# Dummy identity transposes on TensorE: twelve instead of ten at its head, four more ahead of the first scores, and runs of twelve in six later places

**Profile.** How to read it: one execution, slowest core, us unless ns; L and a number is a source line. 1 busy time by engine, 2 the same in 40 slices (tenths; PEclk the granted TensorE clock), 3 DMA queues, 4 the chain that set the end, 5 groups by cost and what they waited for, 6 DMA issues and landing times.

```text
span 409.1 us, 6797 instructions
## 1 busy us (share of the span) xinstructions
PE 356.7 (87%) x2124; PEld 284.2 (69%) x2124; DVE 286.0 (70%) x698; ACT 188.4 (46%) x355; POOL 70.7 (17%) x151
## 2 busy tenths in 40 slices
PE   4999999999999999788989998878986496668994
PEld 3576867778888888555868997755864365646873
DVE  2613543626312216799997999597999999999955
ACT  1354344522357623233438655414546354743492
POOL 3010000070000007271222211542000012000010
PEclk9999999999999999999999999969998889686999
DMA  7872799886998853276898987640535011080201
GB/s 234 282 223 102 244 351 305 290 295 188 291 316 279 261 182 108 97 232 215 271 275 242 329 287 241 211 144 10 171 106 195 6 39 34 16 249 0 73 26 53
DMA packets 70811, 76.41 MB, mean 187 GB/s; under 512 B 5356, under 2 KB 69496, under 8 KB 70776
## 3 DMA queue, kind: packets, MB, share of 16 engines
q1 hardware_dynamic: 65912, 67.80, 52.1%
q0 software_dynamic: 1536, 4.20, 3.0%
q10 hardware_dynamic: 3328, 3.97, 2.9%
HBM read 66.91 MB, written 9.04 MB: 186 GB/s over the span
## 4 chain that ended last, share of the span: by engine, by line
PE 46%; DVE 25%; DMA 9%; issue 9%; SPq 5%; POOL 3%; ACT 2%; ACTq 0%; POOLq 0%; DVEq 0%
PE S L943 12%; PE A L970 9%; PE GU L1026 9%; DVE cand_h L1309 4%; PE O L1036 4%; DVE fold L1321 4%; PE T L957 3%; DVE cand_l L1316 3%; PE A L974 3%; DMA xg<-xs 3%; DMA wg_ring<-Wu 2%; DMA yg<-ys,idx_u 2%; DVE fold L1326 2%; SPq L543 2%; DVE row L1345 2%
## 5 line engine op out<-in xcount | busy, mean ns | idle before, releaser
L1026 PEld LDWEIGHTS GU<-xgT,wg_ring 128*128 128x128 f32 x480 | 56.7, 192 | 6.6 <-issue 5.0
L1026 PE MATMUL GU<-xgT,wg_ring 128*128 128x128 f32 x480 | 59.1, 277 | 2.4 <-DMA wg_ring<-Wu 1.5
L693 ACT ACTIVATE pT<-T 128x512 f32<-128x512 f32 (+1 forms) x64 | 32.4, 513 | 49.7 <-PE T L957 44.1
L974 PEld LDWEIGHTS A<-pT,v_sb 128*128 128x128 f32 (+1 forms) x416 | 51.0, 198 | 5.3 <-issue 2.6
L974 PE MATMUL A<-pT,v_sb 128*128 128x128 f32 (+1 forms) x416 | 52.8, 282 | 2.0 <-DMA v_sb<-ctx 1.3
L1309 DVE MAX8 cand_h<-fold 128x8 f32<-128x801 f32 x56 | 54.4, 981 | 0.1
L943 PE MATMUL S<-k_sb,qT 128*128 128x400 f32 (+2 forms) x128 | 49.5, 526 | 4.0 <-ACT row L769 1.7
L943 PE MATMUL S<-k_sb,xT 128*128 128x400 f32 (+2 forms) x128 | 48.7, 518 | 0.8 <-ACT xT L678 0.8
L970 PE MATMUL A<-v_sb,pT 128*128 128x256 f32 (+1 forms) x208 | 48.6, 380 | 0.2 <-ACT pT L693 0.2
L1321 DVE MATCH_REPLACE8 fold<-cand_h,fold 128x801 f32<-128x801 f32 x48 | 46.8, 977 | 0.0
L957 PE MATMUL T<-ident,row 128*128 128x128 f32 (+1 forms) x208 | 34.0, 285 | 12.9 <-ACT pT L693 7.6
(11 more groups left out here) (165 smaller groups left out, 503.1 us busy)
## 6 DMA issues: line engine op xcount, KB each, us to landing
v_sb<-ctx SPq DMA_DIRECT2D x36, 512.0 KB, 5.0
wg_ring<-Wg SPq DMA_DIRECT2D x30, 256.0 KB, 3.4
wg_ring<-Wu SPq DMA_DIRECT2D x30, 256.0 KB, 4.3
wd_ring<-Wd SPq DMA_DIRECT2D x30, 256.0 KB, 4.0
k_sb<-ctxT SPq DMA_DIRECT2D x16, 400.0 KB, 5.2
xg<-xs SPq DMA_DIRECT2D x30, 128.0 KB, 4.0
ys<-y_sb SPq DMA_DIRECT2D x30, 128.0 KB, 4.1
k_sb<-ctxT SPq DMA_DIRECT2D x8, 402.0 KB, 5.6
```

The costliest lines, as they stand in the source:

```text
L693: act.activation(pT[0:r, i % NPT, :, :].rearrange("p a s -> p (a s)")[:, 0:w], t_bank("pT", *key)[0:r, 0:w], ACT.Copy).then_inc(pTe_done, 1)
L974: mm = pe.matmul(A_bank[:, o * P:(o + 1) * P], v[0:r, a, o * P:(o + 1) * P], pT[0:r, j, a, :], start=m == 0 and o == 0, stop=m == NMC - 1 ...
L1026: mm = pe.matmul(gu_bank(*key)[:, a * F + f * P:a * F + (f + 1) * P], wg_ring[:, w % NWG, a, k, f * P:(f + 1) * P], cols[:, k, :], start=k ...
```

**Timings so far.**

| what | before |
|---|---|
| median of 3 runs (lowest to highest) | 409.37 us (408.64 to 410.01) |
| profiled execution: time, span | 410.86 us, 409.1 us |
| busy: PE, PEld, DVE, ACT, POOL | 356.7, 284.2, 286.0, 188.4, 70.7 us |
| chain that ended last, by engine | PE 46%, DVE 25%, DMA 9%, issue 9%, SPq 5% |
| waits of PE: T for pT evictions, T for the cut row | 7.6 us (longest 6.8), 5.2 us (once) |
| waits of PE: T for xn (L925), O for x_res (L1096) | 3.0 us (longest 2.5), 3.1 us (once) |
| waits of PE: S for xT (the first scores) | 0.8 us (once) |
| DVE busy per 40th of the span, in tenths | 2613543626312216799997999597999999999955 |

**Computes.**

```python
x = x + L0_xattn(layernorm(x), ctx, mask)        # softmax over 1601 context rows
x = x + L0_ffn(layernorm(x), Wr, Wg, Wu, Wd)     # 8 experts, the best 2 for each token
x = x + L1_xattn(layernorm(x), W_qkv, W_o, ..., ctx, ctx, 54)
#   scores = coef * (x @ Wq.T) @ ctx.T; only the 54 largest of a row are kept, then softmax
x = x + L1_ffn(layernorm(x), w1, w2)             # int8-like activations, ternary weights, gelu
```

**Change tried.** The one `warm` step at the head gets twelve transposes instead of ten. Four more stand ahead of the first scores. Ten runs of twelve are put into six other places of the list: one ahead of xgT.1.0, one ahead of xT.3.4, one ahead of h4T.0, two ahead of pT.3.4.0, four ahead of pT.3.5.2 and one ahead of dn.2. The order of all other steps is the same; the list is only wrapped anew, which is why the lines of the diff differ. The core of the diff, with the added lines that hold a `warm`:

```diff
-WARM = 10
+WARM = 12
+WARMS = {10: 4, 11: 12}
...
-ldx.0 stats.1.0 aggr.1.0 var.1.0 rstd.1.0 norm.1.0 warm.0 xT.1.0 xTe.1.0 ldx.2 ldk.1.0.3 ldk.1.0.1 s1.0.1 ldk.1.0.2
+ldx.0 stats.1.0 aggr.1.0 var.1.0 rstd.1.0 norm.1.0 warm.11 xT.1.0 xTe.1.0 ldx.2 ldk.1.0.3 ldk.1.0.1 warm.10 s1.0.1
...
+repH.0.1 repH.1.0 pairL.1 xgl.1.0 maxH.0.2 qTe.3 xgl.1.1 s3e.2.1 s3.3.3 warm.0 xgT.1.0 maxH.1.1 xgTe.1.0 repH.0.2
...
+xabs.0 sq4.1 norm.3.4 repH.3.3 warm.1 xT.3.4 xTe.3.4 qT.4 var.3.5 maxL.3.3 maxH.3.4 pT.3.2.2 xmx.0 gat.6.1 upd.7.0
...
+warm.2 h4T.0 repH.4.4 xmul.1 repL.5.1 repH.5.2 nmax.5 xmul.2 maxL.5.2 maxH.5.3 pTe.3.3.3 h4e.0 maxH.4.5 ldv.3.5.0 q4.2
...
+warm.4 warm.3 pT.3.4.0 x3.3 maxH.5.5 xdeq.1 dn.0 q4e.1 pairH.6 pairL.6 ldv.3.4.1 sq4.3 cent.3 up.2.0 gelu.2.0 maxH.6.0
...
+pT.3.5.1 repL.6.2 pTe.3.5.1 nmax.7 wo.4 gmul.1 maxH.6.2 exp3.7 x3.4 cent.4 pTe.3.5.0 repH.6.2 ginv.2 repH.7.0 warm.8
+warm.7 warm.6 warm.5 pT.3.5.2 maxL.6.3 gdeq.1 maxH.6.3 h4T.1 pvm.3.5.0 pairL.7 maxH.7.1 h4e.1 repH.6.3 sq4.4 pvm.3.5.1
...
+xdeq.4 wo.5 ldv.3.6.1 xmul.4 x3.5 maxH.7.3 sq4.5 q4.4 q4e.4 repL.7.1 repH.7.3 maxL.7.2 maxH.7.4 warm.9 dn.2 fin.2
...
                 elif op == "warm":
-                    for _ in range(WARM):
+                    for _ in range(WARMS.get(key[0], WARM)):
                         pe.transpose(GU_bank[0][:, 0:P], ident[:, :], ident[:, :])
```

More of the change, by code:

```diff
@@ L69 @@
 NHID, NPT, NXGT = 3, 3, 2
-WARM = 10
+WARM = 12
+WARMS = {10: 4, 11: 12}
 N_CONSTS = 12 + E + NTM + max(GT) + len(GROUPS)
 ORDER = """
-ldx.0 stats.1.0 aggr.1.0 var.1.0 rstd.1.0 norm.1.0 warm.0 xT.1.0 xTe.1.0 ldx.2 ldk.1.0.3 ldk.1.0.1 s1.0.1 ldk.1.0.2
[L76 to L79, removed]
+ldx.0 stats.1.0 aggr.1.0 var.1.0 rstd.1.0 norm.1.0 warm.11 xT.1.0 xTe.1.0 ldx.2 ldk.1.0.3 ldk.1.0.1 warm.10 s1.0.1
+ldk.1.0.2 s1.0.2 mask.0 ldx.3 ldx.1 ldk.1.0.0 ldv.1.0.0 fixed stats.1.2 stats.1.1 s1e.0.1 ldv.1.0.1 s1.0.0 s1e.0.2
+s1e.0.0 s1.0.3 aggr.1.1 var.1.1 stats.1.3 s1.1.2 s1e.0.3 rstd.1.1 aggr.1.2 max1.0 norm.1.1 ldv.1.0.3 ldv.1.0.2 s1e.1.2
+s1.1.1 s1e.1.1 exp1.0 aggr.1.3 var.1.3 s1.1.0 ldk.1.1.0 pT.1.0.0 s1e.1.0 ldk.1.1.1 s1.1.3 s1e.1.3 pTe.1.0.0 ldk.1.1.3
+xT.1.1 pT.1.0.1 ldk.1.1.2 ldk.3.0.1 xTe.1.1 max1.1 exp1.1 pvm.1.0.0 var.1.2 rstd.1.2 pTe.1.0.1 s1.2.0 mask.1 pT.1.0.2
 pTe.1.0.2 pvm.1.0.1 s1.2.2 pT.1.0.3 s1e.2.0 wload.1 r1.0 pTe.1.0.3 pvm.1.0.2 norm.1.2 s1e.2.2 pT.1.1.0 s1.2.3 pT.1.1.1
@@ L117 @@
 qT.3 scat.6.0 repH.0.0 scat.4.1 pairH.1 s3.2.3 wg.1.1 s3e.2.3 maxH.0.1 scat.4.0 s3.2.0 s3e.2.0 maxH.1.0 s3.2.1
[L118 to L146, removed]
@@ L147 @@
-pairL.4 var.3.7 rstd.3.7 thr.3 var.3.6 maxL.4.0 repH.4.0 norm.3.7 exp3.3 xT.3.7 s3e.5.3 s3e.5.2 repL.4.0 s3.5.1 xdeq.0
-xmul.0 xTe.3.7 s3e.5.1 q4.0 rstd.3.6 maxH.4.1 norm.3.6 pT.3.2.3 pvm.3.2.2 maxL.4.1 cut.3.0 va4.1 q4e.0 repH.4.1
+repH.0.1 repH.1.0 pairL.1 xgl.1.0 maxH.0.2 qTe.3 xgl.1.1 s3e.2.1 s3.3.3 warm.0 xgT.1.0 maxH.1.1 xgTe.1.0 repH.0.2
+xgT.1.1 xgTe.1.1 xgl.1.2 GU.1.0 silu.1.0 xgT.1.2 s3.3.0 xgl.1.4 xgl.1.3 repH.1.1 upc.1.0 wd.1.1 mul.1.0 wg.1.2
+repL.0.1 wd.1.2 GU.1.1 silu.1.1 xgl.1.7 xgTe.1.2 down.1.0 GU.1.2 upc.1.1 s3e.3.0 nmax.0 ye.1.0 xgT.1.3 silu.1.2 wg.1.3
@@ new lines @@
+wd.1.3 mul.1.1 xgTe.1.3 upc.1.2 wg.1.4 maxH.1.2 xgT.1.4 down.1.1 maxL.0.2 maxH.0.3 xgTe.1.4 repH.1.2 xgl.1.5 mul.1.2
+GU.1.3 ye.1.1 silu.1.3 repH.0.3 s3e.3.3 maxL.1.0 down.1.2 upc.1.3 xgT.1.5 maxH.1.3 wd.1.4 xgl.1.6 wg.1.5 yst.1.0
+ye.1.2 GU.1.4 yst.1.2 xgT.1.6 maxH.0.4 mul.1.3 wd.1.5 wg.1.6 repH.1.3 repH.0.4 repL.1.0 yst.1.1 xgTe.1.5 down.1.3
+wd.1.6 maxH.0.5 silu.1.4 upc.1.4 xgT.1.7 repL.0.2 GU.1.5 s3.3.1 silu.1.5 mul.1.4 upc.1.5 xgTe.1.6 repH.0.5 maxL.0.3
+maxH.0.6 mul.1.5 maxL.1.1 maxH.1.4 xgl.1.8 merge.0 xgTe.1.7 ye.1.3 repL.1.1 down.1.5 ye.1.5 repH.1.4 thr.0 xgl.1.9
@@ new lines @@
+xgl.1.10 wg.1.7 s3.3.2 maxL.1.2 maxH.1.5 down.1.4 repL.1.2 GU.1.6 yst.1.3 xgT.1.8 exp3.0 xgT.1.9 ye.1.4 repH.1.5
+GU.1.7 wd.1.7 silu.1.6 wg.1.8 upc.1.6 cut.0.0 xgTe.1.8 maxL.1.3 pT.3.0.0 pairH.2 yst.1.5 wd.1.8 pairL.2 wg.1.9
+silu.1.7 xgTe.1.9 upc.1.7 mul.1.6 xgl.1.12 down.1.6 pTe.3.0.0 xgT.1.10 s3e.3.2 GU.1.8 ye.1.6 silu.1.8 wd.1.9 pT.3.0.1
+upc.1.8 xgl.1.11 wg.1.10 mul.1.7 down.1.7 rc3.0 ye.1.7 maxH.2.0 yst.1.4 xgl.1.14 wd.1.10 yst.1.6 maxH.1.6 mul.1.8
+GU.1.9 ldk.3.2.2 repH.2.0 xgTe.1.10 silu.1.9 pTe.3.0.1 down.1.8 wg.1.11 ye.1.8 maxL.2.0 wd.1.11 wg.1.12 pT.3.0.2
@@ new lines @@
+pTe.3.0.2 nmax.2 GU.1.10 silu.1.10 upc.1.9 s3e.3.1 ldk.3.2.1 mul.1.9 xgT.1.11 xgT.1.12 maxH.2.1 yst.1.7 repL.2.0
+merge.1 pvm.3.0.0 repH.2.1 upc.1.10 xgTe.1.12 pvm.3.0.1 thr.1 down.1.9 xgTe.1.11 ldv.3.0.2 nmax.1 ldk.3.2.3 maxH.2.2
+maxL.2.1 GU.1.12 repH.2.2 GU.1.11 repL.2.1 xgl.1.13 mul.1.10 maxH.2.3 wd.1.12 exp3.1 ye.1.9 silu.1.11 down.1.10
+pT.3.0.3 xgT.1.14 pvm.3.0.2 wg.1.13 pTe.3.0.3 pvm.3.0.3 upc.1.11 ye.1.10 maxL.2.2 xgT.1.13 silu.1.12 repH.2.3 wd.1.13
+xgTe.1.14 repL.2.2 upc.1.12 yst.1.8 maxH.2.4 mul.1.11 cut.1.0 pT.3.1.0 down.1.11 xgTe.1.13 maxL.2.3 repH.2.4 aTe.0
@@ new lines @@
+ye.1.11 mul.1.12 wg.1.14 GU.1.13 down.1.12 pTe.3.1.0 ldv.3.1.0 silu.1.13 upc.1.13 pairL.3 yst.1.10 GU.1.14 yst.1.9
+maxH.2.5 mul.1.13 pairH.3 maxL.3.0 ye.1.12 yst.1.11 maxH.3.0 silu.1.14 upc.1.14 repL.3.0 wd.1.14 repH.2.5 repH.3.0
+pT.3.1.1 down.1.13 maxH.2.6 ldv.3.1.1 ye.1.13 yst.1.12 maxL.3.1 pTe.3.1.1 mul.1.14 merge.2 down.1.14 ye.1.14 ldv.3.1.3
+pvm.3.1.0 pT.3.1.2 rc3.1 maxH.3.1 yst.1.13 wo.0 thr.2 repL.3.1 repH.3.1 exp3.2 pvm.3.1.1 maxL.3.2 yst.1.14 ldv.3.1.2
+gat.4.0 maxH.3.2 pT.3.1.3 pTe.3.1.2 pvm.3.1.2 cut.2.0 gat.4.1 x3.0 pT.3.2.0 repH.3.2 ldk.3.2.0 upd.4.0 pTe.3.1.3
@@ new lines @@
+pvm.3.1.3 repL.3.2 gat.5.0 pTe.3.2.0 upd.4.1 cent.0 aTe.1 gat.5.1 pT.3.2.1 maxH.3.3 wo.1 gat.6.0 upd.5.0 pvm.3.2.0
+sq4.0 stats.3.4 upd.5.1 va4.0 aggr.3.4 stats.3.5 rs4.0 var.3.4 rstd.3.4 x3.1 ldv.3.2.2 aggr.3.5 gat.7.0 pTe.3.2.1
+xabs.0 sq4.1 norm.3.4 repH.3.3 warm.1 xT.3.4 xTe.3.4 qT.4 var.3.5 maxL.3.3 maxH.3.4 pT.3.2.2 xmx.0 gat.6.1 upd.7.0
+upd.6.0 repH.3.4 upd.6.1 qTe.4 ldv.3.2.3 rstd.3.5 norm.3.5 s3.4.1 s3e.4.1 s3.4.0 s3.4.3 s3e.4.0 stats.3.6 xinv.0
+s3e.4.3 s3.4.2 maxH.3.5 aggr.3.6 gat.7.1 pTe.3.2.2 s3e.4.2 upd.7.1 repH.3.5 xT.3.5 xTe.3.5 nmax.3 qT.5 qTe.5 ldv.3.3.0
@@ L149 @@
+stats.3.7 maxH.3.6 pairH.4 merge.3 xscl.0 ldv.3.3.2 s3.5.0 s3e.5.0 s3.5.2 cent.1 aggr.3.7 maxH.4.0 s3.5.3 pvm.3.2.1
+rc3.2 pairL.4 var.3.7 rstd.3.7 thr.3 var.3.6 maxL.4.0 repH.4.0 norm.3.7 exp3.3 xT.3.7 s3e.5.3 s3e.5.2 repL.4.0 s3.5.1
+xdeq.0 xmul.0 xTe.3.7 s3e.5.1 q4.0 rstd.3.6 maxH.4.1 norm.3.6 pT.3.2.3 pvm.3.2.2 maxL.4.1 cut.3.0 va4.1 q4e.0 repH.4.1
 pairL.5 pairH.5 maxL.5.0 qT.7 pTe.3.2.3 up.0.0 maxH.4.2 xabs.1 ldk.3.3.0 nmax.4 maxH.5.0 pvm.3.2.3 repL.5.0 pT.3.3.0
@@ L153 @@
 xmx.2 pvm.3.3.1 repH.5.1 xinv.2 maxH.4.4 ginv.0 repL.4.2 pvm.3.3.2 gmul.0 maxH.5.2 ldv.3.4.0 pT.3.3.3 xscl.2 xscl.1
-h4T.0 repH.4.4 xmul.1 repL.5.1 repH.5.2 nmax.5 xmul.2 maxL.5.2 maxH.5.3 pTe.3.3.3 h4e.0 maxH.4.5 ldv.3.5.0 q4.2
+warm.2 h4T.0 repH.4.4 xmul.1 repL.5.1 repH.5.2 nmax.5 xmul.2 maxL.5.2 maxH.5.3 pTe.3.3.3 h4e.0 maxH.4.5 ldv.3.5.0 q4.2
 maxL.4.3 repH.4.5 exp3.4 s3.6.3 ldk.3.3.2 s3e.6.3 pvm.3.3.3 xdeq.2 aTe.3 repH.5.3 exp3.5 maxH.4.6 rc3.3 s3.6.2 wo.3
 s3e.6.2 s3.7.2 s3e.7.2 s3.7.3 q4.1 repL.5.2 maxH.5.4 ldv.3.5.1 merge.4 maxL.5.3 q4e.2 thr.4 repH.5.4 s3e.7.3 cut.4.0
-pT.3.4.0 x3.3 maxH.5.5 xdeq.1 dn.0 q4e.1 pairH.6 pairL.6 ldv.3.4.1 sq4.3 cent.3 up.2.0 gelu.2.0 maxH.6.0 up.2.1
@@ new lines @@
+up.2.1 gelu.2.1 pT.3.4.1 xabs.3 pTe.3.4.0 repH.6.0 pT.3.4.2 pTe.3.4.2 pvm.3.4.0 repH.5.5 s3.7.1 maxH.6.1 s3e.7.1
+maxH.5.6 nmax.6 pTe.3.4.1 maxL.6.0 gdeq.0 va4.3 s3.7.0 gabs.2.0 s3e.7.0 merge.5 repL.6.0 ldv.3.4.3 fin.0 thr.5 up.1.0
+gelu.1.0 up.1.1 pT.3.4.3 pvm.3.4.1 pvm.3.4.2 rs4.3 pTe.3.4.3 pvm.3.4.3 xmx.3 cut.5.0 gelu.1.1 maxL.6.1 gmx.2 store.0
+gabs.1.0 aTe.4 ldv.3.5.2 repH.6.1 gmx.1 repL.6.1 pairH.7 rc3.4 xinv.3 maxL.6.2 pT.3.5.0 ginv.1 xscl.3 xdeq.3 maxH.7.0
+pT.3.5.1 repL.6.2 pTe.3.5.1 nmax.7 wo.4 gmul.1 maxH.6.2 exp3.7 x3.4 cent.4 pTe.3.5.0 repH.6.2 ginv.2 repH.7.0 warm.8
@@ new lines @@
+warm.7 warm.6 warm.5 pT.3.5.2 maxL.6.3 gdeq.1 maxH.6.3 h4T.1 pvm.3.5.0 pairL.7 maxH.7.1 h4e.1 repH.6.3 sq4.4 pvm.3.5.1
+va4.4 pTe.3.5.2 xmul.3 exp3.6 gmul.2 dn.1 h4T.2 repH.7.1 maxH.6.4 h4e.2 maxL.7.0 rs4.4 repH.6.4 pvm.3.5.2 q4.3 xabs.4
+q4e.3 maxH.6.5 ldv.3.5.3 xmx.4 repH.6.5 pT.3.5.3 repL.7.0 ldv.3.6.2 fin.1 pTe.3.5.3 up.3.0 ldv.3.7.0 maxH.6.6 maxH.7.2
+rc3.5 xinv.4 merge.6 xscl.4 maxL.7.1 up.3.1 ldv.3.6.0 thr.6 gdeq.2 gelu.3.1 repH.7.2 gelu.3.0 cut.6.0 pvm.3.5.3 aTe.5
+xdeq.4 wo.5 ldv.3.6.1 xmul.4 x3.5 maxH.7.3 sq4.5 q4.4 q4e.4 repL.7.1 repH.7.3 maxL.7.2 maxH.7.4 warm.9 dn.2 fin.2
@@ new lines @@
+pT.3.6.0 repH.7.4 maxH.7.5 repL.7.2 repH.7.5 maxL.7.3 maxH.7.6 up.4.0 merge.7 ldv.3.6.3 thr.7 cut.7.0 va4.5 cut.7.1
+pTe.3.6.0 pvm.3.6.0 pT.3.6.1 cent.5 rs4.5 cut.7.3 pT.3.6.2 pTe.3.6.1 xabs.5 cut.7.2 pvm.3.6.1 up.4.1 pT.3.6.3
+pTe.3.6.2 xmx.5 pvm.3.6.2 gelu.4.0 xinv.5 xdeq.5 rc3.6 xscl.5 gabs.3.0 ldv.3.7.1 pTe.3.6.3 pvm.3.6.3 aTe.6 wo.6
+pT.3.7.0 x3.6 pTe.3.7.0 gmx.3 store.2 pT.3.7.1 ldv.3.7.3 cent.6 pTe.3.7.1 ginv.3 pvm.3.7.0 xmul.5 gelu.4.1 xabs.6 q4.5
```

(7 more changed lines are left out.)

**Forecast.** VectorE's search for the 54th score sets the pace from about 190 us to 390 us, with TensorE on the path where VectorE waits for it and in the last 40 us. Gains sum to about 4 us: 405.2 us, 401.8 to 408.6.

**Effect.** The edit saved 0.55% of the run time.

With the added transposes the kernel takes 406.50 us (median of 20 executions, 403.74 to 412.84); the kernel before took 408.24 us (20 executions, 406.50 to 411.67). The ratio is 0.9945, with a 95% interval of 0.9922 to 0.9968: faster by 1.3 to 3.2 us. The profiled execution took 405.84 us, with a span of 404.0 us.

The account below looks back on a forecast made before the run.

Parts of the forecast that it names:

- The end: Down-projection of tile 2 at 369 us and the chain behind it: about 2 us returned, less what the last cut takes back.
- The stretch at tile 4: Wait of TensorE at 269 us, ahead of tile 4's scores: twelve transposes keep the clock up and return about 2 us.
- strongest way to fail: Clock stays low because runs fill only part of each wait; two runs that don't fit push the chain about 1 us: 410.5 us.
- The clock's fall near 307 and 348 us: Low-clock stretches of TensorE from 307 and 348 us, hidden under a full VectorE: 0 gained.
- The head: Two more transposes at the start and four ahead of the first scores may bring the clock up earlier: 0 to 1 us gained.
- The run ahead of the first expert transposes: Stands in a wait of only 0.42 us; may cost 1 us, mostly taken up by DMA waits behind it.

**Why the prediction was right, and where it was not.**

The main cause of the gain is one run of twelve transposes, the one ahead of the down-projection of tile 2. Eight kernels were traced, one execution each: before, after, and six variants of after with some of the runs left out, all of them, or one made longer. The run stands in a wait of TensorE for VectorE, 40 us ahead of the end, where TensorE is on the path from there on. Without it the granted clock is at half there (0.50, the lower of its two levels, 1.2 of 2.4 GHz) and eight matmuls take 1.89 us; with it they take 1.05 us. From that point to the end the four traces without this run show 38.9 to 39.5 us, the four traces with it all 37.6 us: 1.2 to 1.9 us less, 1.6 us on the mean. The medians differ by 1.74 us, and the ratio's interval allows 1.3 to 3.2 us. With this run alone the kernel took 406.53 us, and with all the others but not this one 408.00 us. All executions of the three variants with the run average 406.9 us (32 of them), all of the three without it 408.4 us (36). The windows of PE show the clock (columns: stretch, its length, then each engine's busy us with its instruction count, the granted clock, DMA share, GB/s), first of the kernel before, then of the kernel after:

```profile
364.00:368.00 4.00, 2.08 (x6) 1.20 (x6) 4.00 (x11) 0.81 (x3) 0.00 (x0) 0.58 0.65 161
368.00:372.00 4.00, 2.39 (x12) 1.96 (x13) 4.00 (x9) 0.87 (x3) 0.74 (x2) 0.50 0.00 0
372.00:376.00 4.00, 4.00 (x22) 3.14 (x21) 3.97 (x7) 0.99 (x2) 0.00 (x0) 0.64 0.00 0
```

```profile
364.00:368.00 4.00, 2.06 (x19) 1.54 (x16) 4.00 (x8) 0.97 (x4) 0.74 (x2) 1.00 0.01 2
368.00:372.00 4.00, 3.31 (x27) 2.84 (x26) 4.00 (x8) 1.75 (x4) 0.00 (x0) 1.00 0.00 0
```

Point by point:

- The end, predicted at about 2 us less what the last cut takes back: right, 1.6 us on the mean of the traces. The cut shows. From the down-projection of tile 2 to the output projection of tile 6 the trace went from 12.96 us (369.61 to 382.57) to 10.86 us (366.38 to 377.24), 2.10 us less. The transposes of tile 7, which wait for its cut, start 13.89 us and 12.03 us behind the down-projection, 1.86 us less. So the cut takes back 0.24 us:

```profile
382.57 1.10 PE L1060 MATMUL O<-wo_sb,aT 128*128 128x256 f32 x4 [0.56 <-ACT aT L787]
383.50 1.04 PE L957 MATMUL T<-ident,row 128*128 128x128 f32 x8
```

```profile
377.24 1.10 PE L1062 MATMUL O<-wo_sb,aT 128*128 128x256 f32 x4 [0.56 <-ACT aT L789]
378.41 1.30 PE L959 MATMUL T<-ident,row 128*128 128x128 f32 x8
```

VectorE starts this cut 11.13 us behind the down-projection in both traces (at 380.74 and 377.51 us), and in all four traces with the run the transposes of tile 7 start 12.03 us behind it. So a faster TensorE ahead of this cut should gain nothing more; that was not tried.

- The stretch at tile 4, predicted at about 2 us because twelve transposes would keep the clock up: wrong, no gain can be shown. The run fills 1.47 us of a wait and leaves 1.62 us idle, and the clock falls all the same; the sixteen scores take 6.76 us, where they take 5.62 us at full clock. This is what the prediction had named as its strongest way to fail, that the runs fill only part of a wait; it happened in this one place, and without the loss that was forecast with it. The stretch from the transpose of tile 4 to the scores of tile 5 is 12.40 us with the change and also 12.40 us with no transposes added. The 13.54 us before, on which the 2 us were built, belonged to one execution. With 24 transposes, which fill the wait, the clock stayed up in the one trace taken and this stretch was 1.3 us shorter, but that kernel's median was 407.45 us, and its time shows no gain: its ratio to before is 1.0011 (0.9973 to 1.0050), an interval that excludes even the 0.9945 of the whole change. Why is open.
- The clock's fall near 307 and 348 us, predicted to cost nothing under a full VectorE: right. From the scores of tile 5 to the down-projection of tile 2 all eight traces show 86.63 or 86.64 us, with the runs in between and without.
- The head, predicted at 0 to 1 us gained: no gain can be shown. The first 28 score matmuls are done at 20.5 us with ten transposes, but in one execution with the same ten at 20.0 us, and between 19.9 and 20.6 us with twelve and four.
- The run ahead of the first expert transposes, predicted to cost up to 1 us that waits for DMA mostly take up: no cost is seen. From these transposes to the transpose of tile 4 it takes 76.6 us with the change (190.79 to 267.34) and 77.0 us with nothing added (190.64 to 267.59).

So the time came out inside the range with a gain of 1.7 us, under half of the 4 us summed, because no gain shows for the term at tile 4 and the end gave 1.6 us in place of 2. That the range was met says little: it reached from 401.8 to 408.6 us and so held 408.24 us, the time with no change at all. And the sum was taken off 409.37 us, a median of three executions that lies 1.1 us above that of twenty. The two profiled executions show a gain of 5.1 us, which is too much by chance: 2.1 us lie ahead of tile 4's transpose, whose start spreads from 265.7 to 270.4 us over the eight traces, and 1.1 us are the stretch above. This start has no order by the runs that stand ahead of it (267.3 to 270.4 us with them, 265.7 to 269.4 us without). The four traces with the run ahead of the down-projection happen to be the four earliest here, which that run, some 95 us later, can't have caused; so only the stretch behind it, and not the whole span, is held for its gain. The timings of the variants are too scattered to tell 1.6 us apart one kernel at a time (with the last five runs alone the ratio's interval is 0.9945 to 1.0022); the cause rests on the stretches of the traces, and on the medians, where all four kernels with the run ahead of the down-projection lie below all four without it, the one with 24 transposes ahead of tile 4 by only 0.5 us.

**What to carry to other kernels.**

In this kernel filler work for the clock paid only in a wait behind which TensorE itself sets the end; under a full VectorE seven runs bought nothing. Look at how much of the wait the filler leaves idle: twelve transposes that left 1.62 us idle let the clock fall, 24 that filled the wait held it, in one trace. And before an idle stretch or a slow one is priced from a single trace, take a second trace of the same kernel: cut at fixed points of the program, some stretches repeat to 0.01 us, others move by 1 us or more.

**What the runs showed of the hardware.**

- The clock falls between waits that are short. With nothing added it fell to half at about 361.3 us, at the end of waits of 0.62 us and 1.58 us with some 1.3 us of work between them, and came back at about 371.5 us. With only the run ahead of the down-projection it fell at about 359.7 us and came back at about 363.1 us, inside the run. The Trainium skill, "TensorE: Matmul & The Clock Gate", in "Part 1: The HAM clock gate (the "warmup" mystery)", says that "the default state is throttled, and activity releases the throttle"; the traces agree, since twelve dummy transposes released it (2.26 us for a run that began at half clock, 1.05 us for the eight matmuls behind it against 1.89 us without). In the trace with 24 transposes ahead of tile 4 the clock fell at about 361.3 us, TensorE then ran little else than the twelve transposes from 361.79 us (2.77 us, nearly all at half clock), and it was back at about 364.7 us.
- The same code meets the fall at different places. The scores of tile 4 with nothing in the wait ahead took 6.87, 6.51, 6.59 and 6.81 us in four executions, and the query projection ahead of them 2.05, 1.50, 1.43 and 1.21 us.
- The granted clock in the records reads 1.00 from the start of the span, but ten transposes take 2.39 us at the head and twelve take 1.47 us at 264 us, and the four behind them 1.12 us where four take 0.60 us at 20.5 us. These are the times of the lower level: at the head TensorE ran at it, as far as the times tell, without the records saying so.
